# Key rows in 2 KB packets, two placing matmuls a batch and look-ups in bursts of eight, in a hybrid layer kernel

**Trace summary.** One profiled execution on the slowest core, in us unless ns is written; L12 is line 12 of the kernel. 1 busy time (PEld: TensorE's weight loads), 2 busy tenths in 40 slices (PEclk: granted clock), 3 DMA queues, 4 the chain that ended last, 5 costly groups with the idle time before them and its releaser, 6 DMA issues. The chain is left out here.

```text
span 1204.8 us, 39360 instructions; the slowest of 8 cores (1194.4 to 1204.8 us)
## 1 busy us (share of the span) xinstructions
PE 914.2 (76%) x15494; PEld 632.9 (53%) x15494; DVE 755.1 (63%) x961; ACT 542.9 (45%) x1527; POOL 256.6 (21%) x193
## 2 busy tenths in 40 slices
PE   6586676865782378989888898888888889567775
PEld 2132234632331157777776677676777767245642
DVE  2899962783766376765766667567676671434783
ACT  3775502244556024444444454444444445741244
POOL 5457742564433000000000000000000000122560
PEclk9699897796886689999999999999999999677776
DMA  3000001000029942432333433334344321100000
GB/s 84 1 0 1 1 14 57 1 1 1 1 34 110 115 111 75 98 106 72 99 96 86 108 87 95 97 86 102 86 97 100 85 66 26 23 1 1 1 1 17
DMA packets 89014, 67.46 MB, mean 56 GB/s; under 512 B 73729, under 2 KB 78466, under 8 KB 84610
## 3 DMA queue, kind: packets, MB, share of 16 engines
q1 hardware_dynamic: 82490, 63.72, 24.2%
q10 hardware_dynamic: 6344, 1.23, 0.9%
HBM read 54.44 MB, written 10.49 MB: 54 GB/s over the span
## 5 line engine op out<-in xcount | busy, mean ns | idle before, releaser
L1874 PE MATMUL rc_ps<-rc_state,rc_step_m 64*64 64x64 f32 x8192 | 412.5, 228 | 56.4 <-issue 20.5
L1848 ACT ACTIVATE rc_state<-rc_ps 128x128 f32<-128x128 f32 x1024 | 284.4, 278 | 323.9 <-PE rc_ps L1874 303.4
L1874 PEld LDWEIGHTS rc_ps<-rc_state,rc_step_m 64*64 64x64 f32 x8192 | 340.1, 135 | 139.3 <-issue 137.1
L1864 PE MATMUL rc_ps<-rcp_v_lean,rc_k_blk 64*64 64x64 bf16 x4096 | 256.4, 192 | 18.2 <-issue 9.6
L1864 PEld LDWEIGHTS rc_ps<-rcp_v_lean,rc_k_blk 64*64 64x64 bf16 x4096 | 196.1, 109 | 20.1 <-issue 19.5
L1815 DVE COPY rc_sq_out<-rc_ps 128x512 f32<-128x512 f32 x64 | 44.2, 691 | 203.4 <-PE rc_ps L1891 203.4
L1952 POOL TENSOR_TENSOR po_y<-po_o,po_rms 128x512 f32<-128x512 f32 x4 | 6.3, 1564 | 675.1 <-DVE po_rms L2044 675.1
L1891 PE MATMUL rc_ps<-rc_state,rc_q_blk 128*8 128x128 f32 x2048 | 108.5, 276 | 5.4 <-issue 4.9
L1011 PE MATMUL f_ps<-f_qk,ident 128*128 128x256 f32 x256 | 76.5, 470 | 24.2 <-DVE f_qk L874 24.2
L277 POOL TENSOR_TENSOR ss_prod<-ss_state,ss_c_all 128x512 f32<-128x512 f32 x64 | 80.1, 1279 | 39.1 <-ACT ss_c_all L302 22.1
L715 POOL TENSOR_TENSOR f_pv<-f_s,f_v 128x2048 f32<-128x2048 f32 x16 | 71.9, 4500 | 70.0 <-ACT f_s L769 70.0
(11 more groups left out here) (257 smaller groups left out, 1014.3 us busy)
## 6 DMA issues: line engine op xcount, KB each, us to landing
rc_k_row<-kr_d SPq DMA_DIRECT2D x128, 256.0 KB, 4.0
rcp_v_lean<-vp_d SPq DMA_DIRECT2D x62, 144.0 KB
rcp_k_lean<-kp_d SPq DMA_DIRECT2D x186, 24.0 KB
sq_d<-rc_sq_out SPq DMA_DIRECT2D x128, 32.0 KB
vp_d<-pr_v_parts SPq DMA_DIRECT2D x6, 384.0 KB, 5.0
by_token<-sq_d SPq DMA_DIRECT2D x32, 64.0 KB, 4.0
kp_d<-pr_k_parts SPq DMA_DIRECT2D x8, 192.0 KB, 8.2
prw_cv<-in_L_attn_b_v_conv_w SPq DMA_DIRECT2D x1, 1024.0 KB, 5.5
```

What stands on the lines that cost most here:

```text
L1848: act.activation(state[:, b, (t + 1) % RING, :, :], ps[:, 2 * b + t % 2, 0:HH * RV].rearrange("p (h v) -> p h v", v=RV), ACT.Tanh).then_in ...
L1864: nc.tensor.matmul(ps[at, 2 * b + t % 2, h * RV:(h + 1) * RV], k_blk[at, c % 2, t % TC, b, TWO * h:TWO * (h + 1), :].rearrange("r e n -> r ...
L1874: last = nc.tensor.matmul(ps[at, 2 * b + t % 2, h * RV:(h + 1) * RV], step_m[at, c % 2, t % TC, b * HH + h, :, :].rearrange("p e n -> p (e ...
```

**Timings so far.**

| what | value |
|---|---|
| time, median of 3 | 1206.66 us (1203.6 to 1207.01) |
| the profiled execution's own time | 1206.87 us |
| its span on the slowest core | 1204.8 us |
| spans of the 8 cores | 1194.4 to 1204.8 us |
| TensorE busy, matmuls | 914.2 us (76%), 15494 instructions |
| TensorE busy, weight loads | 632.9 us (53%), 15494 instructions |
| VectorE busy | 755.1 us (63%) |
| ScalarE busy | 542.9 us (45%) |
| GpSimd busy | 256.6 us (21%) |
| first and last start of an advance | 433.7 and 1023.8 us |

**Task.**

```python
def step(S, inp):
    k_t, v_t, q_t, d_t = inp
    kn = k_t / (jnp.linalg.norm(k_t, axis=-1, keepdims=True) + EPS_NORM)
    qn = q_t / (jnp.linalg.norm(q_t, axis=-1, keepdims=True) + EPS_NORM)
    retrieved = jnp.einsum('bhnv,bhn->bhv', S, kn)
    delta = v_t - retrieved
    S = jnp.tanh(d_t[..., None, None] * S + kn[..., None] * delta[..., None, :])
    Sq = jnp.einsum('bhnv,bhn->bhv', S, qn)
    out = Sq * (Sq * jax.nn.sigmoid(Sq))
    return (S, out)
```

**Change tried.** Four things change together. The scratch of key rows is laid out with the steps of one pair of batch and head together, so a chunk's load brings 4 runs of 2048 bytes to each partition and not one of 8192. The head masks move from the keys to the values: `k_blk` has 2 rows of heads and not 4, and a new `v_blk` holds the values of both heads side by side, zero where the row is another head's, so a batch is placed by 2 matmuls with 128 columns each and not by 4 with 64. VectorE builds `v_blk`, and so waits for the values that TensorE waited for; their load moves to two chunks ahead. The look-ups of four steps go in one burst of 8 matmuls every fourth step, with a ring of 8 states.

```diff
--- before.py
+++ after.py
@@ -1154,7 +1154,7 @@
 
 
     sb, _ = alloc(nc, ctx, "rcm_")
-    return {"same4": sb("same4", [P, J, RN]), "row_heads": sb("row_heads", [P, P // J, HH * TWO]),
+    return {"same4": sb("same4", [P, J, RN]), "row_heads": sb("row_heads", [P, P // J, HH * TWO]), "own_half": sb("own_half", [P, HH]), "own_first": sb("own_first", [P, TWO]),
             "same_n": sb("same_n", [P, RN]), "own": sb("own", [P, J]), "own_two": sb("own_two", [P, TWO]),
             "own_rows": sb("own_rows", [P, J])}
 
@@ -1178,8 +1178,8 @@
     with layer_scope(nc) as ctx:
         sb, sem = alloc(nc, ctx)
         w_qk, wv, c_qk, cv, wa, a_log, dt_b = (w[n] for n in ("w_qk", "wv", "c_qk", "cv", "wa", "a_log", "dt_b"))
-        same4, row_heads, same_n, own, own_two, own_rows = (
-            masks[n] for n in ("same4", "row_heads", "same_n", "own", "own_two", "own_rows"))
+        same4, row_heads, same_n, own, own_two, own_rows, own_half, own_first = (
+            masks[n] for n in ("same4", "row_heads", "same_n", "own", "own_two", "own_rows", "own_half", "own_first"))
         wa_rep, a_exp = sb("pr_wa_rep", [P, HH, J, RN]), sb("pr_a_exp", [P, HH])
         head_sum, spread = sb("pr_head_sum", [P, J, REP]), sb("pr_spread", [P, UNITS, J, RN])
         sg = sb("pr_sg", [P, UNITS, T])
@@ -1228,7 +1228,7 @@
 
                     sp.wait_ge(kr_ready, b * NT + m + 1)
                     for h in range(HH):
-                        sp.dma_start(kr_d[:, m * P:(m + 1) * P, b * HH + h, :].rearrange("j t n -> t j n"),
+                        sp.dma_start(kr_d[:, b * HH + h, m * P:(m + 1) * P, :].rearrange("j t n -> t j n"),
                                      kr[:, m, h * J * RN:(h + 1) * J * RN].rearrange("p (j n) -> p j n", j=J)).then_inc(k_stored, 16)
                 for m in range(NT):
 
@@ -1488,7 +1488,9 @@
 
                 dve.wait_ge(masks_built, 1)
                 nc.vector.tensor_reduce(out=same_n[:, :], in_=same4[:, :, :].rearrange("p j n -> p n j"), op=ALU.add, axis=AXX)
-                nc.vector.tensor_reduce(out=own_rows[:, :], in_=row_heads[:, :, :].rearrange("p r j -> p j r"), op=ALU.add, axis=AXX)
+                link(nc.vector.tensor_reduce(out=own_rows[:, :], in_=row_heads[:, :, :].rearrange("p r j -> p j r"), op=ALU.add, axis=AXX))
+                nc.vector.tensor_reduce(out=own_half[:, :], in_=own_rows[:, :].rearrange("p (h e) -> p h e", e=TWO), op=ALU.add, axis=AXX)
+                nc.vector.tensor_reduce(out=own_first[:, :], in_=own_rows[:, :].rearrange("p (h e) -> p e h", e=TWO), op=ALU.add, axis=AXX)
                 link(nc.vector.tensor_reduce(out=own[:, :], in_=same4[:, :, :], op=ALU.add, axis=AXX))
                 nc.vector.tensor_reduce(out=own_two[:, :], in_=own[:, :].rearrange("p (i e) -> p e i", e=TWO), op=ALU.add, axis=AXX)
 
@@ -1626,7 +1628,7 @@
 
     SQ0, SPARE = 4, 6
 
-    RING = 4
+    RING, EVERY = 8, 4
 
     WARM = 36
 
@@ -1634,16 +1636,17 @@
     HALF = TWO * RN
     with layer_scope(nc) as ctx:
         sb, sem = alloc(nc, ctx)
-        k_row = sb("rc_k_row", [P, 2, TC, PAIRS, RN])
+        k_row = sb("rc_k_row", [P, 2, PAIRS, TC, RN])
         lean = sb("rc_lean", [P, TC, PAIRS, RN])
         step_m = sb("rc_step_m", [P, 2, TC, PAIRS, TWO, RN])
         q_blk = sb("rc_q_blk", [P, 2, TC, PAIRS, J])
-        k_blk = sb("rc_k_blk", [P, 2, TC, B, HH * TWO, RN], BF16)
+        k_blk = sb("rc_k_blk", [P, 2, TC, B, TWO, RN], BF16)
+        v_blk = sb("rc_v_blk", [P, 2, TC, B, HH, RV], BF16)
         k_lean, v_lean = parts
         state = sb("rc_state", [P, B, RING, HH, RV])
         table = sb("rc_table", [P, 1])
         sq_out = sb("rc_sq_out", [P, 2, TC // TWO, HH, RV])
-        same_n, own, own_two, own_rows = (masks[n] for n in ("same_n", "own", "own_two", "own_rows"))
+        same_n, own, own_two, own_half, own_first = (masks[n] for n in ("same_n", "own", "own_two", "own_half", "own_first"))
         ps = ctx.enter_context(nc.psum_tensor("rc_ps", [P, 8, 512], F32))
         dve_step, sq_in = sem("rc_dve_step"), sem("rc_sq_in")
         row_in = [sem("rc_row_in0"), sem("rc_row_in1")]
@@ -1672,8 +1675,8 @@
         def load_rows(eng, c, heads=range(J)):
 
             for j in heads:
-                eng.dma_start(k_row[RN * j:RN * (j + 1), c % 2, :, :, :].rearrange("p t x n -> p (t x n)"),
-                              bc(kr_d[j, c * TC:(c + 1) * TC].rearrange("t x n -> (t x n)").unsqueeze(0), RN, TC * PAIRS * RN)).then_inc(row_in[c % 2], 16)
+                eng.dma_start(k_row[RN * j:RN * (j + 1), c % 2, :, :, :].rearrange("p x t n -> p x (t n)"),
+                              bc(kr_d[j, :, c * TC:(c + 1) * TC, :].rearrange("x t n -> x (t n)").unsqueeze(0), RN, PAIRS, TC * RN)).then_inc(row_in[c % 2], 16)
 
         def load_keys(eng, c, paced=False):
 
@@ -1692,7 +1695,7 @@
             s, t0 = c % 2, c * TC
             for i in range(TWO):
                 if paced:
-                    eng.wait_ge(arg_ps[i], (c - 1) * TC + FIRST + i)
+                    eng.wait_ge(arg_ps[0], (c - 2) * TC + FIRST + i)
                 eng.dma_start(v_lean[HALF * i:HALF * i + KR, s, :, :, :].rearrange("r t b v -> r (t b v)"),
                               bc(vp_d[i, :, :, t0:t0 + TC, :, :].rearrange("a r t b v -> (a r) (t b v)").unsqueeze(0),
                                  PARTS, HROWS, TC * B * RV)).then_inc(values_in[s], 16)
@@ -1724,13 +1727,9 @@
             for c in range(CHUNKS):
                 if c > 0:
                     store(c - 1)
-                if 0 < c < CHUNKS - 1:
-
-                    for b in range(B):
-                        sp.wait_ge(arg_ps[b], last_step(c - 1))
-                    load_values(sp, c + 1, paced=True)
                 if c + 2 < CHUNKS:
                     sp.wait_ge(blk_ready, prepared(c))
+                    load_values(sp, c + 2, paced=True)
                     load_keys(sp, c + 2, paced=True)
                 if c + 3 < CHUNKS:
                     sp.wait_ge(lean_ready, prepared(c + 1))
@@ -1771,11 +1770,11 @@
                 n, at, now = len(steps), slice(steps.start, steps.stop), slice(c * TC + steps.start, c * TC + steps.stop)
                 if i == 0:
                     dve.wait_ge(row_in[s], (c // 2 + 1) * ROW_LD)
-                nc.vector.tensor_tensor(k_row[:, s, at, :, :], k_row[:, s, at, :, :],
-                                        bc(kcol[:, :, :, now].rearrange("p b h t -> p t (b h)").unsqueeze(3), P, n, PAIRS, RN),
+                nc.vector.tensor_tensor(k_row[:, s, :, at, :], k_row[:, s, :, at, :],
+                                        bc(kcol[:, :, :, now].rearrange("p b h t -> p (b h) t").unsqueeze(3), P, PAIRS, n, RN),
                                         ALU.mult).then_inc(rank_ready, 1)
                 dve.wait_ge(rank_ready, done)
-                nc.vector.tensor_tensor(lean[:, at, :, :], lean[:, at, :, :], k_row[:, s, at, :, :],
+                nc.vector.tensor_tensor(lean[:, at, :, :], lean[:, at, :, :], k_row[:, s, :, at, :].rearrange("p x t n -> p t x n"),
                                         ALU.subtract).then_inc(lean_ready, 1)
 
             def widen(c, i):
@@ -1796,8 +1795,11 @@
 
                 s, at = c % 2, slice(steps.start, steps.stop)
                 dve.wait_ge(keys_in[s], (c // 2 + 1) * KEYS_LD)
-                for r in range(HH * TWO):
-                    last = nc.vector.tensor_scalar(k_blk[:, s, at, :, r, :], k_lean[:, s, at, :, :], own_rows[:, r:r + 1], None, ALU.mult)
+                for e in range(TWO):
+                    nc.vector.tensor_scalar(k_blk[:, s, at, :, e, :], k_lean[:, s, at, :, :], own_first[:, e:e + 1], None, ALU.mult)
+                dve.wait_ge(values_in[s], (c // 2 + 1) * VALUES_LD)
+                for h in range(HH):
+                    last = nc.vector.tensor_scalar(v_blk[:, s, at, :, h, :], v_lean[:, s, at, :, :], own_half[:, h:h + 1], None, ALU.mult)
                 last.then_inc(blk_ready, 1)
 
             def queries(c):
@@ -1854,16 +1856,13 @@
 
                 c = t // TC
                 begun = [piece.start for piece in pieces(c)]
-                if t % TC == 0 and b == 0:
-                    pe.wait_ge(values_in[c % 2], (c // 2 + 1) * VALUES_LD)
                 if t % TC in begun and b == 0:
                     pe.wait_ge(blk_ready, prepared(c) - len(begun) + begun.index(t % TC) + 1)
-                for h in range(HH):
-                    for i in range(P // HALF):
-                        at = slice(HALF * i, HALF * (i + 1))
-                        nc.tensor.matmul(ps[at, 2 * b + t % 2, h * RV:(h + 1) * RV],
-                                         k_blk[at, c % 2, t % TC, b, TWO * h:TWO * (h + 1), :].rearrange("r e n -> r (e n)"),
-                                         v_lean[at, c % 2, t % TC, b, :], start=(h == 0), stop=False, skip_group_check=True)
+                for i in range(P // HALF):
+                    at = slice(HALF * i, HALF * (i + 1))
```

(13 more changed lines are left out.)

**Predicted.** The prediction placed the effect in the recurrence, bound by the loop of state, advance and tanh, by TensorE in look-up steps, plus fetch pauses. Terms +13 + 1 - 9 - 5 - 3 = -3 us gave 1203 us, range 1180 to 1224.

**Effect.** Run time went up by 4.8%.

The changed kernel takes 1264.05 us (1255.65 to 1271.37, 4 runs) against 1206.09 us before, a ratio of 1.0482 with a 95% interval of 1.0405 to 1.0559: 58 us slower. I had forecast 1203 us.

What follows compares the result with a forecast made beforehand.

Steps and rivals of the forecast that it cites:

- That the loop is two kinds of step and a pause at each fetch: Recurrence: steps of 0.97 us without look-ups, 1.10 with, give 530 us; the other 60 us are pauses for instruction fetches.
- The 2 KB packets in the way of the fetches: Recurrence: remaining 96 pauses shrink about 0.05 us, with fewer instructions per us and 2 KB packets: 5 us less.
- The placing matmuls: Recurrence: half of the 4096 matmuls with their loads go; steps gain at most 3 us, 16 fewer pauses 9 us.
- The bursts: Recurrence look-ups: a second group of four adds 0.08 to 0.21 us in each of 128 bursts: 10 to 27, likely 13.
- The start: Start of the recurrence: VectorE now waits for the values that held TensorE for 8.6 us; about 1 us more.

**Why the prediction was wrong.**

I forecast 1203 us from 1206.66; the change took the kernel to 1264.05 us against 1206.09, 4.8% slower. The cause is the new layout of the key rows. It cuts every row load into packets of 2048 bytes where they had 8192, and TensorE's own instruction fetches come later, as the DMA engines are busy with these packets (0.80 on the median in the 2 us ahead of a fetch that ends a stop, 0.20 ahead of all fetches of the loop). TensorE runs out of instructions: it stops for over 2 us 93 times on the eight cores together, where it never did before, and for up to 5.6 us on the slowest core. With all else changed and the rows in the old layout the kernel took 1180.54 us, 83.5 us less than the full change (90 us by the ratios to the kernel before measured beside each); with the row layout alone added to the kernel before it took 1311.26 us.

**That the loop is two kinds of step and a pause at each fetch: right.** I read 0.97 and 1.10 us for the steps, 530 us for the undisturbed loop, and 60 us of pauses at the borders between blocks of instructions. From the starts of the tanh in all cores, the undisturbed loop is 530 us (4.145 us for four steps) and the remainder, pauses and low clock, 57 to 65 us; the steps that come over 2 us late recur every 4.385 steps where the instruction queue moves a packet every 4.41. That up to all eight cores pause at the same steps shows that the place is set by the program; that the spacing follows the packets of the instruction queue, and not the 16 steps between two row loads, shows that it is the fetch. The page "Runtime: NRT & Kernel Launch" of the Trainium skill, in "Instruction fetch mechanics", says that instructions come in 16 KiB blocks of 256 over a DMA queue; the trace agrees (111 packets, 1.82 MB, 16 KB each). It calls the cost of a block border "mostly hidden"; here it isn't, at 57 to 65 us in 1206 before and 77 to 117 us after, with the low clock in both.

**The 2 KB packets in the way of the fetches, taken as part of a 5 us gain: wrong, and this is the step that failed.** I held that a fetch has to wait for the packet in front of it, so that shorter packets would let it through sooner, and the sum had no term for longer pauses. The layout cost 83.5 us instead. What counts is the whole backlog. The four loads of a chunk have 128 packets with 8192 bytes and 512 with 2048, for the same 1 MB. In the DMA records from 445 to 1000 us, one of 8192 bytes took 0.51 us on the mean before, and none over 1.4. One of 2048 bytes took 0.084 us on the median in the changed kernel, but 0.17 us on the mean, so 0.67 us for the same bytes, with single packets up to 4.9 us. The loads landed in 5.9 us and not 4.0. With the four loads issued three steps apart and not one, with the same packets, the mean was 0.124 us a packet (0.50 us for the same bytes), the kernel took 1210.4 us in its one execution, and TensorE's stops of over 2 us fell from 93 to 13. With the same rows in the same order in SBUF, but in one run of 8192 bytes, the loop took 561 to 571 us and not 612 to 652, though that kernel as a whole took 1227.42 us for the many small stores it needs. So the small packets make the pauses, and mostly where they are crowded. The page "DMA: Bandwidth & Descriptors" of the Trainium skill, in "Queues, rings and completion order", says that a DMA engine goes round its queue rows and drains a whole packet, there a group of several descriptors, from one before it switches. By that rule a fetch can stand behind such a group of row descriptors, which fits the runs; what stood ahead of one fetch on its own engine no run here shows.

**The placing matmuls, 12 us of gain: right in sign, under half the size.** I counted 9 us for 16 fewer fetches and 3 us for the steps. Halving them, with the value loads moved, took 28.0 us: the kernel with bursts alone took 1208.56 us and with bursts and placing (the old rows) 1180.54 us. Of the loop's 28 us, 5 are the steps (128 x 0.036 us) and 23 the pauses and the clock, from 54 to 31 us. The 4096 instructions fewer give not only fewer borders, 100 and not 116, but more time between them, 5.1 steps where it was 4.4. The remaining pauses shrank as well, from 0.46 to 0.31 us a border, three times the 0.05 us that I had put. That the longer spacing is the reason fits, but no run separates it.

**The bursts, 13 us of loss: near in the steps, but no loss in the time.** They added 10 us to the undisturbed loop when put in alone, at the low end of my 10 to 27, and their pauses shrank by 8 us, so that the time stayed the same (ratio 0.9981, 0.9956 to 1.0006). Four steps with a burst are 4.223 us without and 4.187 us with the wide placing.

**The start, 1 us of loss: right without the rows, 8 us with them, on the slowest cores.** From the first instruction of the recurrence to the first advance it is 25.3 us before, 26.2 with placing and bursts, and 33.4 in the full change (over the eight cores 25 to 27, 26 to 28 and 28 to 33 us). The key parts are queued behind the row loads there, and VectorE waits 11.5 us for them and not 4.6 as before.

**Where the 83.5 us lie.** The changed kernel is 83.5 us slower than it is with the old rows. On the profiled slowest cores of the two kernels the loop makes up 88 us of that and the start 7; the other stages are 12 us shorter on that core. Some of the 88 us are no pause but the clock that falls behind one. Behind a stop of 4.9 us the granted clock was 0.75 on the mean over 11 us, and 0.93 over the loop against 0.99 before. How the 88 us divide between stops and clock I have not separated. Which packet a fetch stands behind stays open too: in the stop from 958.9 to 964.5 us, for one, the fetch's packet ran from 961.6 to 962.95 and TensorE went on 1.6 us after it.

**What to carry to other kernels.**

Where an engine runs a long unrolled program, look at its own fetches in the profile: pauses that end in "issue", in the middle of a chain with no semaphore, at a constant spacing of instructions, with a packet of the instruction queue that ends inside each of them. Loads in the background then cost by how many packets they queue at once and not only by their bytes; keep their runs long, issue them apart, and count instructions as a cost of their own (4096 fewer, with the value loads moved, gave 28 us here). Measure a layout change apart from the rest: this one hid 30 us of gain behind 83.5 us of loss.

**What I had not expected of the hardware.**

TensorE stood up to 5.6 us without instructions, while the DMA engines were busy only 39% of the loop on the mean; in the 2 us ahead of a late fetch they were 80% busy on the median, and in a stop of 4.9 us all of them in its first 2.5 us. Four packets of 2048 bytes took 0.67 us on the mean where one of 8192 took 0.51, and 0.50 once their loads were issued further apart. And pauses fall at the same steps in all eight cores, for instance step 9 in all eight and step 34 in seven.
